# Vision tower on one core: row sums of the expert weights on ACT in the first maxima pass, a rewritten output stage, and the fold of the second attention's weights moved

## The chip, the core and the metric

One core of one Trainium2 chip. Its engines are PE (matmul, with PEld for its weight loads), DVE (vector), ACT (scalar functions), POOL and SP; here SP only issues DMAs, and POOL also issues the indirect ones. The metric is the device time of one execution in microseconds (us).

## What is computed

Eight images of 3 x 64 x 64 become 2048 tokens of 192 numbers (16 tiles of 128 tokens) and go through two layers, each an attention and a block of experts, all with residuals. Layer 0's attention is fake-quantised to 8 bits at every step:

```python
def fake_quant(x):
    scale = max(max(abs(x)), 1e-8) / 127
    return clip(round(x / scale), -127, 127) * scale
# layer 0, attention: 12 heads of 16, 8 images of 256 tokens
scores = fake_quant(q @ k.T / 4)          # q, k, v are quantised too
attn = fake_quant(softmax(scores))
ctx = fake_quant(attn @ v)
y = ctx @ fake_quant(w_out).T
r = fake_quant(y) + fake_quant(x)
rn = (r - r.mean(tokens)) / sqrt(r.var(tokens) + 1e-5)
h = h + fake_quant(rn)
# layer 0, experts: 8 experts, two per token, D = 192, FF = 768
h = h + top-2 mixture of gelu(norm(h) @ w1[e]) @ w2[e]
# layer 1, attention: products of weights can be formed ahead
q = norm(h) @ W_attn[q] @ P_q             # k and v alike, DK = 96
h = h + causal_softmax(q, k) @ v @ W_back @ W_proj + b_proj
# layer 1, experts: 8 with biases, two per token, and a shared one
```

Each `scale` is a maximum over a whole tensor, so the next operation waits for the last element. The program multiplies the expert weights as pairs of 16-bit halves, and needs a power of two per weight matrix before it can split them; the row sums of the title (sums of absolute values, which bound the maximum) are for that scale.

## The kernel before, in words

The program is a sequence of blocks. In a block each engine runs its own list of instructions, ordered by semaphores (`wait_ge`, `then_inc`); at a block's end all engines meet at a barrier. After attention 0, and after the experts of layer 0, `reuse_semaphores` (L86) clears the semaphores (a POOL instruction) and adds one more barrier, L92.

`Weigher` (L98) brings expert weights in by SP, a piece per matrix and expert: 128 x 1536 numbers of the first matrix (768 KB) or 128 x 1152 of the second (576 KB). `total` (L130) sums a piece's rows on ACT, `weigh` and `weigh_turn` (L155) take its maximum on DVE, `offer` (L162) reduces over experts on DVE, `reduce` (L169) is an all-reduce over partitions on POOL, `scales` makes the powers of two on DVE with four small operations. A wait in `load` keeps a place from being overwritten before it was weighed.

Attention 0, after its projections, runs these stages:
- **First maxima pass** (L711 to L771). PE multiplies q and k for 24 tiles of four heads (`score`, L717); DVE takes each tile's maximum (L762), two tiles of PSUM in turn. SP loads the heads of the next images (`load_heads`, L469, once per three tiles). POOL rounds x and v meanwhile. After tile 24, DVE reduces the 24 maxima (L765), POOL all-reduces, and DVE makes the score scale. ACT has no work in it.
- **Second pass** (to L835). PE multiplies the same tiles again, DVE quantises them into `v16` (L817), ACT takes exponentials (L805) for the sums of the softmax. `v16` is written here for the first time.
- **Context stage** (L921 to L1037). Four turns of twelve head pairs. PE rebuilds a pair's scaled scores in PSUM (`shift`, L938 and L941), ACT takes the exponential (L992), DVE rounds (L1019), PE multiplies by v (`mix`, L958), with three buffers. At each turn's start DVE copies v (`vnow`); twice a turn it reads the result (`take`, L1005 and L1007). SP loads 16 weight pieces of layer 0, four per turn, and DVE weighs them (L155) between its roundings.
- **Output stage** (L1040 to L1200). DVE rounds the whole context (L1149, L1150), PE transposes it, ACT copies it out (L1115), PE multiplies by `w_out` (L1095), ACT copies `y` (L1120), DVE takes its maxima (L1153). After an all-reduce on POOL, DVE scales `y` (L1164, L1165), adds x (L1166), takes the statistics (L1169), normalises (L1178) and takes the maximum (L1181). After a second all-reduce, DVE rounds half of the result (L1187 and the next) and ACT the other (L1129, L1132); PE transposes both back (L1106); DVE adds tile by tile to `h` (L1191) with that tile's statistics (L1195). ACT sums the 16 pieces of layer 1's experts in the gaps, and the stage ends with `offer`, `reduce`, `scales`.

The second block of `experts` (L1712) runs 23 groups of tokens: POOL gathers rows by token (L1733), PE multiplies up and down, DVE and ACT do the activation, and POOL adds the results into memory (`add`, L1741). POOL's last two waits are for the last two adds to have landed. In layer 0, SP loads the weights of attention 1 at the block's start, and `h` from memory at its end (four loads, `back`). L1714 is the block's end.

Attention 1's first block starts with the **fold**: PE multiplies `wa` by `pm` and `wb` by `wp` (L2241, L2246), DVE takes the maximum of the products, POOL all-reduces it, DVE makes scales, ACT writes the high 16-bit halves (`wc1`) and three copies of them for each head (`wch`, through `copies` and `triple`), DVE the low halves. Of this, DVE's maxima stand before the statistics of `h` (L2373), and the low halves and copies after the first norms (L2390). PE's turn of the normed rows (L2256) comes next, and its first projection (L2275) waits for both.

## Time and the profile before

| what | value |
|---|---|
| time, median of 3 runs | 1139.86 us (1137.92 to 1142.38) |
| the profiled execution: time, span | 1139.99 us, 1138.2 us |
| PE, PEld busy | 757.2 us (67%), 544.8 us (48%) |
| DVE, ACT, POOL busy | 739.8 us (65%), 610.6 us (54%), 347.2 us (31%) |
| mean granted clock of PE | 0.743 |
| DMA | 102.43 MB, mean 90 GB/s |

Busy shares are means over stages with different limits, so a change is judged in its own stage. Times in the trace count from the span's start. The granted clock is a share of full speed: 0.50 is the lower of PE's two levels, 1.2 GHz, and 1.00 the upper, 2.4 GHz; a stage's figure is a mean.

### The profile page before, as it was taken

What the parts mean: (1) busy time and instruction counts of PE and PEld (TensorE: products, weight loads), DVE (VectorE), ACT (ScalarE), POOL (GpSimd) and SP (SyncE); (2) the same over time, 40 slices, a digit from 0 to 9 for tenths busy, and PEclk for the clock granted to TensorE, in tenths of its full rate; (3) what the DMA queues carried; (4) which work ended last, traced back from release to release, by engine and by line L of the source; (5) the groups of instructions that cost most, each with busy time, mean ns of one, the idle gap of its engine ahead of it and who ended that gap; (6) DMA issues with size and microseconds to landing.
All of it is one profiled execution on the core that took longest, in us unless ns stands there. A gap on an engine that the chain in (4) does not pass through costs nothing. (4 is left out here: it accounts for less than half of the span.)

```text
span 1138.2 us, 20601 instructions
## 1 busy us (share of the span) xinstructions
PE 757.2 (67%) x6943; PEld 544.8 (48%) x6944; DVE 739.8 (65%) x1416; ACT 610.6 (54%) x1125; POOL 347.2 (31%) x259
## 2 busy tenths in 40 slices
PE   4646685441796212039999839773775796999994
PEld 2434342221574102028998624332444465888873
DVE  2159798997798777955444345893877984444431
ACT  1227004999674655415555329663883751666652
POOL 6700450000000000026776433474001201477652
PEclk9759555555787655559999959755557799999998
DMA  3000210000541728622333265480000851233331
GB/s 96 10 1 15 71 34 21 15 14 7 189 157 67 267 101 289 214 54 47 59 59 50 34 207 182 145 332 27 1 2 20 302 193 56 36 56 56 52 47 14
DMA packets 57523, 102.43 MB, mean 90 GB/s; under 512 B 9139, under 2 KB 39167, under 8 KB 57451
## 3 DMA queue, kind: packets, MB, share of 16 engines
q1 hardware_dynamic: 41066, 84.93, 21.6%
q0 software_dynamic: 16384, 16.53, 9.5%
q8 instruction: 46, 0.75, 0.3%
q14 instruction: 27, 0.21, 0.1%
HBM read 74.15 MB, written 27.13 MB: 89 GB/s over the span
## 5 line engine op out<-in xcount | busy, mean ns | idle before, releaser
L1773 PE MATMUL m_pu<-m_xgT,m_w 128*128 128x256 f16 (+1 forms) x1380 | 156.8, 264 | 5.3 <-DVE m_xgT L1880 2.9
L1773 PEld LDWEIGHTS m_pu<-m_xgT,m_w 128*128 x1380 | 127.9, 100 | 28.9 <-issue 8.6
L717 PE MATMUL a_pp<-a_room 16*128 16x256 bf16 x384 | 90.0, 412 | 71.2 <-DVE a_v L817 43.1
L1792 PE MATMUL m_py<-m_w,m_hT 128*128 x1404 | 129.2, 248 | 0.9 <-DVE m_yo L1898 0.7
L1792 PEld LDWEIGHTS m_py<-m_w,m_hT 128*128 128x128 f16 x1404 | 111.2, 98 | 10.6 <-issue 2.3
L1880 DVE COPY m_xgT<-m_px 128x768 f16<-128x768 f16 (+1 forms) x46 | 22.9, 497 | 139.5 <-PE m_px L1763 139.5
L1849 ACT ACTIVATE m_pu<-m_pu,m_b,m_unit 128x256 f32<-128x256 f32 (+1 forms) x138 | 64.0, 505 | 74.4 <-PE m_pu L1773 72.7
L717 PEld LDWEIGHTS a_pp<-a_room 16*128 16x128 bf16 x384 | 48.2, 136 | 112.7 <-DVE a_v L817 53.6
L805 ACT ACTIVATE a_ex<-a_v,a_nb 128x256 bf16<-128x256 f16 x192 | 94.3, 492 | 7.3 <-DVE a_nb L829 7.3
L1888 DVE SCALAR_TENSOR_TENSOR m_hT<-m_pu,m_unit,m_hT 128x512 f16<-128x512 f32 (+1 forms) x138 | 85.8, 663 | 18.7 <-ACT m_hT L1842 18.6
L1733 POOL DMA_INDIRECT m_xg<-xn_d,m_token x70 | 69.9, 998 | 42.2 <-PE m_px L1763 22.4
L1842 ACT ACTIVATE m_hT<-m_pu,m_unit 128x512 f16<-128x512 f32 (+1 forms) x138 | 81.1, 631 | 0.0
L1853 ACT ACTIVATE m_pu<-m_pu,m_unit 128x512 f32<-128x512 f32 (+1 forms) x69 | 41.2, 597 | 68.9 <-PE m_pu L1773 68.4
L1741 POOL DMA_INDIRECT out_h<-m_yo,m_token x39 | 62.1, 1592 | 49.3 <-DVE m_yo L1898 38.4
L1741 POOL DMA_INDIRECT h_d<-m_yo,m_token x39 | 62.0, 1591 | 40.3 <-DVE m_yo L1898 25.6
L992 ACT ACTIVATE a_e<-a_pt,a_sc 128x1024 f32<-128x1024 f32 x48 | 52.0, 1113 | 14.5 <-PE a_pt L941 8.9
L817 DVE TENSOR_SCALAR a_v<-a_pp,a_sc 128x2048 f16<-128x2048 f32 x24 | 56.4, 2350 | 2.4 <-PE a_pp L717 2.4
L2120 POOL TENSOR_TENSOR hv_parts<-hv_raw,hv_parts 128x1536 f16<-128x1536 f32 (+1 forms) x16 | 43.6, 2731 | 43.2 <-ACT hv_raw L2115 34.7
L762 DVE TENSOR_REDUCE a_mxs<-a_pp 128x1 f32<-128x2048 f32 x24 | 52.8, 2280 | 1.8 <-PE a_pp L717 1.8
L2668 DVE SCALAR_TENSOR_TENSOR a_hl<-a_e,a_hl 128x1152 f16<-128x1152 f32 x32 | 42.5, 1356 | 11.5 <-ACT a_hl L2646 11.2
L1303 POOL DMA_INDIRECT m_xg<-xn_d,m_token x8 | 8.1, 1006 | 135.8 <-DVE m_token L1677 134.0
L1898 DVE TENSOR_SCALAR m_yo<-m_py,m_share 128x192 f32<-128x192 f32 x78 | 29.6, 414 | 25.6 <-PE m_py L1792 25.6
(402 smaller groups left out, 1659.6 us busy)
## 6 DMA issues: line engine op xcount, KB each, us to landing
a_room<-in_m_w SPq DMA_DIRECT2D x12, 768.0 KB, 4.5
a_room<-in_m_w SPq DMA_DIRECT2D x12, 576.0 KB, 5.2
m_stage<-in_m_w SPq DMA_DIRECT2D x8, 768.0 KB, 5.6
hv_raw<-in_m_w SPq DMA_DIRECT2D x8, 768.0 KB, 6.4
w1h_d<-hv_parts SPq DMA_DIRECT2D x8, 768.0 KB, 4.0
m_w<-w1h_d SPq DMA_DIRECT2D x8, 768.0 KB, 8.8
m_stage<-in_m_w SPq DMA_DIRECT2D x8, 576.0 KB, 6.2
hv_raw<-in_m_w SPq DMA_DIRECT2D x8, 576.0 KB, 6.3
```

The costliest lines, as they stand in the source:

```text
L717: last = nc.tensor.matmul(pp[:, n % 2, j, qt * S:(qt + 1) * S], qkb[:, k % 2, h, qt * P:(qt + 1) * P], qkb[:, k % 2, H + h, :], start=True ...
L762: v.tensor_reduce(mxs[:, n:n + 1], pp[:, n % 2], AX.XY, ALU.max, apply_absolute_value=True).then_inc(read, 1)
L805: last = act.activation(ex[:, n % 2, r], v16t[:, n, r, :], ACT.Exp, bias=nbt[:, n, r:r + 1], scale=scale, accum_out=sumst[:, n, r:r + 1])
L817: v.tensor_scalar(v16t[:, n], pp[:, n % 2].rearrange("p j (t q) -> p (j t) q", q=S), col["f_s"], HALF, ALU.mult, ALU.add).then_inc(read, 1)
L992: act.activation(e[:, j], pt[:, j], ACT.Exp, scale=col["s_s"]).then_inc(raised[j], 1)
L1733: pool.indirect_dma_start(xg[:, m % 2, j, :], None, xn_d, bass.IndirectOffsetOnAxis(ap=token[:, n:n + 1], axis=0)).then_inc(got[m % 2], 16)
L1741: pool.indirect_dma_start(total_d, bass.IndirectOffsetOnAxis(ap=token[:, n:n + 1], axis=0), yo[:, m % 2, j, :], None, compute_op=ALU.add). ...
L1773: last = nc.tensor.matmul(pu[:, u, q // 2, (q % 2) * w:(q % 2 + 1) * w], w1e[:, wpart, tail * FF + q * P:tail * FF + (q + 1) * P], xgT[:, ...
L1792: last = nc.tensor.matmul(py[:, j * D:(j + 1) * D], hT[:, u, hpart, q * w + j * P:q * w + (j + 1) * P], w2e[:, wpart, q * D:(q + 1) * D], ...
L1842: act.activation(hT[:, u, 0, n * 2 * w:(n + 1) * 2 * w], pu[:, u, n, 0:2 * w], ACT.Identity, scale=unit[:, 1:2]).then_inc(hhigh, 1)
L1849: act.activation(pu[:, u, n, q * w:(q + 1) * w], pu[:, u, n, q * w:(q + 1) * w], ACT.Relu, bias=b1[:, bass.ds(e * FC + 2 * n + q, 1)], sca ...
L1888: last = v.scalar_tensor_tensor(hT[:, u, 1, third], pu[:, u, n, 0:2 * w], unit[:, 1:2], hT[:, u, 0, third], ALU.mult, ALU.subtract)
```

## The change

The line numbers below are those of before.

- **First maxima pass.** SP loads 32 weight pieces, of both layers' experts, into eight places that lie in `v16`: four ahead of everything, then four behind each load of heads, each waiting for its place's sum. ACT sums them with `total`. DVE does `offer` before the last tile, POOL `reduce` ahead of the score maximum's all-reduce, DVE `scales` behind the reduction of the 24 maxima.
- **Context stage.** SP's loads, the 16 weighings on DVE, `offer`, POOL's `reduce` and `scales` go.
- **Output stage.** DVE rounds the context in four groups; PE starts with the first and takes transposes and products in turn; DVE takes two of the four copies out of PSUM from ACT (`y_peak` is the maximum of one part of `y`, as before). ACT scales half of `y`. The residual's addition is fused with the last scaling and gives the row sums (`accum_out`); ACT sums the squares of the deviations, DVE subtracts the mean into `dy` and takes its maximum, which is multiplied by the reciprocal deviation. The final rounding is halved by tokens: the first half of both channels on DVE, the second on ACT. Tiles are added to `h` in pairs. The 16 sums on ACT and the closing `offer`, `reduce`, `scales` go.
- **Semaphores.** `reuse_semaphores` becomes `close`, which issues nothing, and a `retire` in a later block's place: POOL clears the semaphores of one part while the next part has begun. It stands ahead of the second block of experts' front part and ahead of the score block of attention 1.
- **Fold.** It moves from attention 1's first block to the end of the second block of layer 0's experts, as class `Folded` with the same operations: POOL clears `wch` at that block's start and all-reduces behind its last add; PE, ACT and DVE fold behind their last group. `wch` and `wc1` lie in the room of `rhot`, a table of the experts' front block. Attention 1's DVE begins with the statistics of `h`.

```diff
+def close(self):
+    self.done, self.sems = self.sems, []
...
+def retire(self):
+    self.nc.clear_and_free_semaphores(self.done)
+    self.done = []
...
+spare = v16[:].rearrange("p b h k s -> p (b h k s)").bitcast(F32)
+weigher = Weigher(c, a, "a0n", 0, 4, s2, places=[spare[:, 2 * FF * n:2 * FF * (n + 1)]
+                                                 for n in range(8)])
+PIECES = 4 * E
...
+weigher.load(sp, 0, 4)
 for k in range(2, B + 2):
     sp.wait_ge(scored, 3 * (k - 1))
     load_heads(sp, k)
+    weigher.load(sp, 4 * (k - 1), min(4 * k, PIECES))
...
+@block.scalar
+def _(act):
+    for n in range(PIECES):
+        weigher.total(act, n)
...
+weigher.reduce(pool)
 pool.wait_ge(peaked, 1)
 pool.partition_all_reduce(peak[:, 5:6], top[:, 5:6], P, RMAX).then_inc(reduced, 1)
...
     dve.wait_ge(scored, n + 1)
     v.tensor_reduce(mxs[:, n:n + 1], pp[:, n % 2], AX.XY, ALU.max,
                     apply_absolute_value=True).then_inc(read, 1)
+    if n == TILES - 2:
+        weigher.offer(dve)
 dve.wait_ge(read, TILES)
 v.tensor_reduce(top[:, 5:6], mxs[:], AX.X, ALU.max).then_inc(peaked, 1)
+weigher.scales(dve, link)
...
-@block.sync
-def _(sp):
-    weigher.load_turn(sp, 0)
-    with sp.Fori(1, B // 2) as i:
-        weigher.load_turn(sp, i)
...
-if n % 3 == 1:
-    weigher.weigh_turn(dve, i, n // 3)
 if n == 9:
     take(i, 0)
...
-weigher.offer(dve)
-weigher.scales(dve, Chain(dve, link_sem).link)
 dve.wait_ge(reduced, 1)
...
-@block.sync
-def _(sp):
-    weigher.load(sp, 0, 2)
-    sp.wait_ge(rounded, 1)
-    weigher.load(sp, 2)
...
+def turn_context(g):
+    pe.wait_ge(rounded, g + 1)
     if g >= 2:
         pe.wait_ge(kept, g - 1)
...
+def project(g):
+    if g < 2:
+        pe.wait_ge(kept, g + 1)
+    else:
+        pe.wait_ge(taken, g - 1)
...
-pe.wait_ge(rdone, 1)
-pe.wait_ge(lifted, 2)
+turn_context(0)
+turn_context(1)
+project(0)
+turn_context(2)
+project(1)
+turn_context(3)
+project(2)
+project(3)
 for g in range(4):
-    if g >= 2:
-        pe.wait_ge(added, 4 * (g - 1))
+    if g < 2:
+        pe.wait_ge(rdone, 1)
+    else:
+        pe.wait_ge(raised, 3)
+        pe.wait_ge(added, 2 * (g - 1))
...
+    act.activation(cT[:, :, g * 512:(g + 1) * 512],
+                   pb[0:DC, g, :].rearrange("p (k t) -> p k t", k=2), ACT.Copy)\
+       .then_inc(kept, 1)
+for b in range(8):
+    keep(b)
+act.wait_ge(scaled, 1)
+act.activation(y[:, 1], y[:, 1], ACT.Identity, bias=magic[:, 0:1],
+               scale=col["f_y"][0:DC]).then_inc(lifted, 1)
+act.wait_ge(lifted, 1)
+act.activation(y[:, 1], y[:, 1], ACT.Identity, bias=magic[:, 1:2]).then_inc(lifted, 1)
+for k in range(2):
+    act.wait_ge(middled, k + 1)
+    act.wait_ge(squared, k)
+    act.activation(squares, y[:, k], ACT.Square, bias=mean[:, 1, k:k + 1],
+                   accum_out=sq[:, k:k + 1]).then_inc(squared, 1)
 act.wait_ge(spread, 1)
 act.activation(rt[:], rs[:], ACT.Sqrt).then_inc(rooted, 1)
-for n in range(8, 11):
-    weigher.total(act, n)
 act.wait_ge(inverted, 1)
-act.activation(y[:, 1], y[:, 1], ACT.Identity, bias=magic[:, 0:1],
-               scale=col["i_r"][0:DC]).then_inc(lifted, 1)
-act.wait_ge(lifted, 1)
-act.activation(ri[:, 1], y[:, 1], ACT.Identity, bias=magic[:, 1:2]).then_inc(lifted, 1)
-for n in range(11, 16):
-    weigher.total(act, n)
+for k in range(2):
+    act.activation(dy[:, k, EARLY:T], dy[:, k, EARLY:T], ACT.Identity, bias=magic[:, 0:1],
+                   scale=rt[:, k:k + 1]).then_inc(raised, 1)
+act.wait_ge(raised, 2)
+act.activation(ri[:, :, EARLY:T], dy[:, :, EARLY:T], ACT.Identity, bias=magic[:, 1:2])\
+   .then_inc(raised, 1)
...
+for g in range(4):
+    group = slice(4 * g, 4 * g + 4)
+    link(v.tensor_scalar(ctx0[:, group], ctx0[:, group], col["f_c"], MAGIC, ALU.mult, ALU.add))
+    v.tensor_scalar(ci[:, group], ctx0[:, group], MAGIC, None, ALU.subtract)\
+     .then_inc(rounded, 1)
...
+for g in range(2, 4):
+    dve.wait_ge(turned, g + 1)
+    v.tensor_copy(cT[:, :, g * 512:(g + 1) * 512],
+                  pb[0:DC, g % 2, :].rearrange("p (k t) -> p k t", k=2)).then_inc(taken, 1)
+    y_peak(2 * g - 4)
+    y_peak(2 * g - 3)
+for b in range(4, 8):
+    last = y_peak(b)
...
+v.tensor_tensor(col["f_y"], col["f_y"], col["u_y"], ALU.mult).then_inc(scaled, 1)
+dve.wait_ge(scaled, 1)
+link(v.tensor_scalar(y[:, 0], y[:, 0], col["f_y"][0:DC], MAGIC, ALU.mult, ALU.add))
+link(v.tensor_scalar(y[:, 0], y[:, 0], MAGIC, None, ALU.subtract))
 for k in range(2):
-    for n in range(4):
-        last = v.bn_stats(st[:, k, n, :], y[:, k, n * 512:(n + 1) * 512])
+    if k:
+        dve.wait_ge(lifted, 2)
+    v.scalar_tensor_tensor(y[:, k], y[:, k], col["s_y"][0:DC], xnT[:, k], ALU.mult, ALU.add,
+                           accum_out=rsums[:, k:k + 1]).then_inc(summed, 1)
+    dve.wait_ge(summed, k + 1)
+    v.tensor_scalar(mean[:, 0, k:k + 1], rsums[:, k:k + 1], 1.0 / T, None, ALU.mult)
+    v.tensor_scalar(mean[:, 1, k:k + 1], rsums[:, k:k + 1], -1.0 / T, None, ALU.mult)\
+     .then_inc(middled, 1)
+for k in range(2):
+    dve.wait_ge(middled, k + 1)
+    last = v.tensor_scalar(dy[:, k], y[:, k], mean[:, 0, k:k + 1], None, ALU.subtract)
 link(last)
 for k in range(2):
-    last = v.bn_aggr(mv[:, k, :], st[:, k].rearrange("p n s -> p (n s)"))
+    last = v.tensor_reduce(far[:, k:k + 1], dy[:, k], AX.X, ALU.max, apply_absolute_value=True)
 link(last)
-v.tensor_scalar(rs[:], mv[:, :, 1], EPS, None, ALU.add).then_inc(spread, 1)
+dve.wait_ge(squared, 2)
+v.tensor_scalar(rs[:], sq[:], 1.0 / T, EPS, ALU.mult, ALU.add).then_inc(spread, 1)
...
+link(v.tensor_tensor(far[:], far[:], rs[:], ALU.mult))
+v.tensor_reduce(top[0:DC, 0:1], far[:], AX.X, ALU.max).then_inc(peaked, 1)
...
+link(v.reciprocal(col["i_r"], col["s_r"]))
+v.tensor_scalar(rt[:], rs[:], col["i_r"][0:DC], None, ALU.mult).then_inc(inverted, 1)
...
+for k in range(2):
+    last = v.tensor_scalar(dy[:, k, 0:EARLY], dy[:, k, 0:EARLY], rt[:, k:k + 1], MAGIC,
+                           ALU.mult, ALU.add)
+link(last)
+v.tensor_scalar(ri[:, :, 0:EARLY], dy[:, :, 0:EARLY], MAGIC, None, ALU.subtract)\
+ .then_inc(rdone, 1)
+for n in range(NT // 2):
+    g, j = n // 2, 2 * (n % 2)
+    pair = slice(2 * n, 2 * n + 2)
+    dve.wait_ge(back, g + 1)
+    v.scalar_tensor_tensor(c.h[:, pair, :], pb[:, g % 2, j * D:(j + 2) * D]
+                           .rearrange("p (t d) -> p t d", t=2), col["s_r"], c.h[:, pair, :],
+                           ALU.mult, ALU.add).then_inc(added, 1)
+    if n >= 1:
+        dve.wait_ge(added, n)
+        for t in (2 * n - 2, 2 * n - 1):
+            v.bn_stats(c.stats[:, t, :], c.h[:, t, :])
+dve.wait_ge(added, NT // 2)
+for t in (NT - 2, NT - 1):
+    last = v.bn_stats(c.stats[:, t, :], c.h[:, t, :])
+last.then_inc(measured, 1)
...
+pq = pu[:, MAXT % 2]
+if following:
+    following.signals()
...
+if following:
+    following.load(sp)
     for m in (MAXT - 2, MAXT - 1):
         sp.wait_ge(stored[m % 2], moved(m // 2, m % 2))
     for i in range(4):
...
+if following:
+    following.clear(pool)
 for m in range(MAXT):
     if m + 2 < MAXT:
         gather(m + 2)
...
 add(MAXT - 1)
+if following:
+    following.reduce(pool)
 for m in (MAXT - 2, MAXT - 1):
     pool.wait_ge(stored[m % 2], moved(m // 2, m % 2))
...
+if following:
+    following.fold(pe, pq)
...
+def clear(self, pool):
+    pool.memset(self.wch, 0.0).then_inc(self.cleared, 1)
+def fold(self, pe, pq):
+    pe.wait_ge(self.loaded, self.COUNT)
...
+def high(self, act, pq):
+    act.wait_ge(self.folded, 3)
+    act.activation(self.wo[0:DK, :], pq[0:DK, 2, 0:D], ACT.Copy).then_inc(self.wfolded, 1)
+    act.wait_ge(self.wscaled, 1)
...
+def reduce(self, pool):
+    pool.wait_ge(self.wpeaked, 1)
+    pool.partition_all_reduce(self.wscale, self.top[:, 2:3], P, bass.bass_isa.ReduceOp.max)\
+        .then_inc(self.wreduced, 1)
...
+                           apply_absolute_value=True)
+link(last)
+v.tensor_reduce(self.top[:, 2:3], self.top[:, 0:2], AX.X, ALU.max).then_inc(self.wpeaked, 1)
+dve.wait_ge(self.wreduced, 1)
...
+for m in range(2):
+    dve.wait_ge(self.whigh, m + 1)
+    v.scalar_tensor_tensor(self.wc1[0:DC + m, 1, m, :], pq[0:DC + m, m, 0:3 * DK], wscale[0:DC + m],
+                           self.wc1[0:DC + m, 0, m, :], ALU.mult, ALU.subtract).then_inc(self.wlow, 1)
+dve.wait_ge(self.cleared, 1)
...
+dve.wait_ge(self.copied, 4)
...
-pool.memset(wch[:], 0.0).then_inc(cleared, 1)
-pool.wait_ge(cleared, 1)
 pool.memset(xs[DC:DC + 1, 0, 1, :], XS).then_inc(cleared, 1)
+pool.memset(xs[DC:DC + 1, 1, 1, :], 0.0).then_inc(cleared, 1)
 pool.wait_ge(cleared, 2)
-pool.memset(xs[DC:DC + 1, 1, 1, :], 0.0).then_inc(cleared, 1)
+pool.memset(vp[:, :, :, VW - 1:VW], 1.0).then_inc(cleared, 1)
 pool.wait_ge(cleared, 3)
...
     turn_rows(g)
-pe.wait_ge(wfolded, 1)
-pe.wait_ge(copied, 4)
-pe.wait_ge(cleared, 3)
+pe.wait_ge(cleared, 2)
 project(0)
...
 def _(dve):
     v = nc.vector
     link = Chain(dve, chain).link
-    link(v.memset(top[:], 0.0))
-    for m in range(2):
...
-c.reuse_semaphores()
+c.close()
 back = [c.lasting(f"back{i}") for i in range(4)]
 with ExitStack() as held:
-    weights, load, count = attention1_weights(c, a, held)
-    experts(c, a, scratch, 0, scratch["h"], None, load, count, back)
-    c.reuse_semaphores()
+    weights = Folded(c, a, held)
+    experts(c, a, scratch, 0, scratch["h"], None, weights, back)
+    c.close()
     halves = attention1(c, a, scratch, weights, back)
 experts(c, a, scratch, 1, out, halves)
 c.reuse_semaphores(last=True)
```

## Rows read from the trace of the kernel before

**Rows 1.** Busy time by stage: window, length, busy time (instructions) of five engines, clock, DMA.

```profile
121.70:178.60 56.90, 44.99 (x192) 24.16 (x192) 53.78 (x31) 0.00 (x0) 28.95 (x5) 0.50 0.11 28
292.30:366.90 74.60, 63.31 (x864) 47.20 (x864) 63.26 (x94) 53.30 (x49) 0.69 (x2) 0.84 0.43 149
366.90:424.80 57.90, 10.44 (x80) 7.22 (x80) 45.06 (x84) 34.63 (x48) 1.08 (x3) 0.56 0.51 191
```

**Rows 2.** Timeline of ACT in the output stage: start, duration, instruction.

```profile
399.03 1.47 ACT L130 ACTIVATE a_room<-a_room 128x1536 f32<-128x1536 f32 x1
```

**Rows 3.** First maxima pass: DVE's first and last timeline rows, its tiles as a group.

```profile
121.80 0.06 DVE L759 MEMSET a_half<- 128x1 f32 x1 [4.30 <-PEq L498]
...
L762 DVE TENSOR_REDUCE a_mxs<-a_pp 128x1 f32<-128x2048 f32 x24 | 52.8, 2280 | 1.8 <-PE a_pp L717 1.8
...
176.54 0.18 DVE L765 TENSOR_REDUCE a_top<-a_mxs 128x1 f32<-128x24 f32 x1
```

**Rows 4.** Busy time of two stretches with much DMA, columns as in rows 1.

```profile
450.00:456.00 6.00, 0.00 (x0) 0.00 (x0) 1.81 (x2) 2.79 (x2) 0.00 (x0) 0.50 1.00 410
...
740.00:760.00 20.00, 16.92 (x142) 6.37 (x140) 20.00 (x24) 14.90 (x11) 13.84 (x6) 0.50 0.98 376
```

**Rows 5.** DMA issues, output stage: count, size of one, us from issue to landing.

```profile
a_ctx<-in_m_w SPq DMA_DIRECT2D x1, 768.0 KB, 4.4
```

**Rows 6.** Groups by line, context stage: busy, mean ns, idle time before and releasers.

```profile
L992 ACT ACTIVATE a_e<-a_pt,a_sc 128x1024 f32<-128x1024 f32 x48 | 52.0, 1113 | 14.5 <-PE a_pt L941 8.9 <-DVE a_at L1019 5.3
...
L155 DVE TENSOR_REDUCE peaks<-a_room 128x1536 f32 (+3 forms) x16 | 24.7, 1547 | 0.0
```

**Rows 7.** Timeline of ACT, context stage; in brackets idle time and releaser.

```profile
297.31 12.92 ACT L992 ACTIVATE a_e<-a_pt,a_sc 128x1024 f32<-128x1024 f32 x12 [0.17 <-PE a_pt L941]
...
313.21 1.11 ACT L992 ACTIVATE a_e<-a_pt,a_sc 128x1024 f32<-128x1024 f32 x1 [1.34 <-DVE a_at L1019]
...
359.16 1.11 ACT L992 ACTIVATE a_e<-a_pt,a_sc 128x1024 f32<-128x1024 f32 x1
```

**Rows 8.** Timeline of DVE, output stage and the start of the next.

```profile
366.99 0.06 DVE L1140 MEMSET a_magics<- 96x1 f32 x1 [0.56 <-PEq L921]
...
368.13 1.82 DVE L1149 TENSOR_SCALAR a_ctx<-a_ctx,a_sc 128x3072 f32<-128x3072 f32 x1
...
384.20 2.35 DVE L1164 TENSOR_SCALAR a_y<-a_y,a_sc 96x4096 f32<-96x4096 f32 x1
...
388.97 4.42 DVE L1166 TENSOR_TENSOR a_y<-a_y,a_xnT 96x4096 f32<-96x4096 f32 x1
...
401.98 4.42 DVE L1181 TENSOR_REDUCE a_top<-a_y 96x1 f32<-96x4096 f32 x1
...
407.27 1.28 DVE L1187 TENSOR_SCALAR a_y<-a_y,a_sc 96x2048 f32<-96x2048 f32 x1
...
421.74 0.15 DVE L162 TENSOR_REDUCE peak<-peaks 128x2 f32<-128x16 f32 x1
...
424.88 1.17 DVE L1496 BATCH_NORM_AGGREGATE m_mean<-stats 128x2 f32<-128x6 f32 x16 [1.74 <-PEq L92]
```

**Rows 9.** Timeline of PE, output stage.

```profile
411.54 1.44 PE L1106 MATMUL a_pb<-identb,a_room 96*128 96x96 bf16 x16 [31.84 <-ACT a_room L1132]
```

**Rows 10.** Timeline from layer 0's last add to attention 1's first projection.

```profile
656.43 1.55 POOL L1741 DMA_INDIRECT h_d<-m_yo,m_token  x1 [2.67 <-DMA h_d<-m_yo,m_token]
...
672.05 4.25 DVE L2373 BATCH_NORM_STATS2 a_st<-h 128x6 f32<-128x192 f32 x16
...
683.61 7.95 PE L2275 MATMUL a_pq<-a_xs,a_wch 96*128 96x512 f16 x36 [0.90 <-DVE a_xs L2395]
```

**Rows 11.** Line 1714, the block's end: duration ns, first and last start.

```profile
L1714 POOLq DRAIN  x1: 6097/6097/6097, 660.2 to 660.2; - x1
```

**Rows 12.** DMA issues around that block's end, columns as in rows 5.

```profile
h<-h_d SPq DMA_DIRECT2D x4, 384.0 KB, 4.5
```

**Rows 13.** Timeline of POOL at the end of the tokenisation.

```profile
62.32 0.37 POOL L216 PARTITION_ALL_REDUCE a_peak<-a_top  x1 [5.93 <-issue]
```

More of the change, by code:

```diff
@@ L1112, in _, with keep @@
                     def _(act):
-                        for g in range(4):
-                            act.wait_ge(turned, g + 1)
-                            act.activation(cT[:, :, g * 512:(g + 1) * 512],
-                                           pb[0:DC, g % 2, :].rearrange("p (k t) -> p k t", k=2), ACT.Copy)\
-                               .then_inc(kept, 1)
-                        for b in range(8):
+                        def keep(b):
                             act.wait_ge(multiplied, b + 1)
@@ L1349, in split_low @@
                 nc.vector.scalar_tensor_tensor(lo, src, scale, hi, ALU.mult, ALU.subtract).then_inc(low, 1)
+            if not layer:
+                c.retire()
             with nc.Block() as block:
@@ L1695, in experts @@
             py = c.ps(f"{L}_py", [P, 512], F32, s1)
[L1696 to L1697 removed]
+            xturned, xkept, upped, acted, hhigh, out = (
+                c.sem(f"{L}f_{n}") for n in ("xturned", "xkept", "upped", "acted", "hhigh", "out"))
             lowered, downed, stored = ((c.sem(f"{L}f_{n}0"), c.sem(f"{L}f_{n}1"))
@@ L1919, in _ @@
                         step(m // 2, m % 2)
+                    if following:
+                        following.low(dve, pq)
 class Shared:
@@ L2161, in attention1 @@
         cx = c.sb("a1_cx", [P, NT, H, HD1], F32, s)
-        wsc = c.sb("a1_wsc", [P, 4], F32, s)
-        wscale, wunscale, vscale, sscale = (wsc[:, i:i + 1] for i in range(4))
         halves = Halves(c, a, scratch, s)
```

262 lines of the change are left out of this document (109 added, 153 removed).

## The prediction

> **What bounds the kernel now.** I read the busy time by stage first [rows 1]. No engine bounds the whole: each stage between two barriers has its own limit, and the change touches four stages. In the first maxima pass DVE is busy 53.8 of 56.9 us, ACT not at all, and the DMA engines 0.11 of the time. In the context stage PE and DVE are both busy 63 of 74.6 us. In the output stage DVE is busy 45 of 57.9 us, nearly all of it one serial chain. Then come the groups by line and each engine's instructions in order of time, to see in what order a stage ends, and last the stretch from the end of layer 0's experts to layer 1's first projection, where compute engines sit idle before a barrier.
>
> **First maxima pass: 32 row sums are added.** ACT has nothing to do here, and a piece costs it 1.47 us at most plus an accumulator read [rows 2], so 32 pieces need under 47 us. That hides under the pass. The loads do not. Sixteen pairs of 786,432 and 589,824 bytes are 22.0 MB, and SP queues four pieces behind each load of heads, one such group every three tiles. The pass lasts from 121.8 to the reduce that ends at 176.72 [rows 3]. Saturated stretches move 410 GB/s in one case, 376 in another [rows 4]; I take 400, so 55.0 us. The eight head loads of the pass now take 0.11 of 56.9 us, 0.78 us each; seven stand ahead of the last piece, 5.5 us. A 768 KB piece on a quiet queue lands 4.4 us after issue [rows 5], of which 1.9 is its data at 410, so 2.5 us is latency. The last piece lands at 121.8 + 2.5 + 55.0 + 5.5 = 184.8. ACT ends 1.4 us later, and then DVE, which waits for all 32 sums before its last tile, still has the small maximum (0.2), the last tile (2.28 [rows 3]) and the 0.18 us reduce: 188.9 against 176.72, and 0.2 more for the four scale operations that now stand before the score scale. **+12 us.** Queued behind that wait on DVE are the last tile and the score scale, and all engines wait for these at the barrier. Head loads also come later behind the pieces; that is inside the DMA sum, since PE and DVE would otherwise be through first. Bounds: 410 GB/s with the heads hidden gives +5, 376 gives +16. The Trainium skill's page DMA: Bandwidth & Descriptors, section Where 436 GB/s comes from, says that loads from HBM are held to about 358 GB/s for one core; the sum by it would be 6.5 us later, 1130. The 410 row speaks against it.
>
> **Context stage: 16 weighings leave DVE.** They are 24.7 us of DVE [rows 6]. DVE falls to about 39 us, so PE (63 busy) and ACT (48 exponentials, 52.0) are left as the limits. ACT runs twelve in 12.92 us where nothing holds it; at a turn of the loop it stands, 1.34 us in the row shown [rows 7]. All its idle time is 14.5 us, 8.9 for PE and 5.3 for DVE's rounding [rows 6]. What stays at each turn: the last rounding, PE's last mix, two reads of the context (0.55 each) and the copies of V must still go by before the next rounding; of about 3 us, ACT's three buffers cover all but one. The start (1.4) stays too. I leave half of the idle time: 7 us gained (between 5, if only the waits for DVE go, and 13). The tail from the end of the last exponential, 360.27, to the next stage at 366.99 [rows 7, 8] is 6.7 us; without a weighing in it and without the second all-reduce and four scale operations it is about 3.6, 3 more. **-10 us**, bounds -7 and -16. The 64.6 us then left are about PE's busy time of now, so more than this needs a better granted clock than the 0.84 of the stage [rows 1]. SP's 16 loads and POOL's all-reduce go with it; they hid nothing and delayed nothing.
>
> **Output stage.** Rounding in four groups lets PE start after a quarter of the first two operations, 1.0 instead of 3.6 us [rows 8]; the rest of that pipe keeps its length, as DVE takes two of the four copies from ACT: -2.5. Between the y scale and the second maximum, from 384.20 to 406.40, 22.2 us go [rows 8]. The new chain there: two half passes of scaling (1.2 each, half of 2.35), two sums with the residual that also give the row sums, two subtractions of the mean (1.3 each), two maxima (2.2 each, half of 4.42), small operations and the square root, 2.2 together. No operation of the trace shows that fused sum; a plain addition of two float32 tiles costs 2.2 for half of it [rows 8], and I take 2.3 (bounds 2.2 and, if its speed is halved, 4.4). Sum: 2.4 + 4.6 + 2.6 + 4.4 + 2.2 = 16.2, so -6.0. ACT's half of y (two operations, 4 us) ends before DVE needs it at 5.2, and its squares run under DVE's subtractions and maxima, with three us to spare. Quantising r: PE's transposes wait today for ACT's last result, at 411.54 [rows 9], 4.3 us after the scale is there at 407.27 [rows 8]; DVE's early half is ready after 2.7, one small operation more: -1.2. Adding tiles in pairs saves eight fixed costs, -1.0. Then the closing maximum, all-reduce and four scale operations go, and the semaphore clear with its barrier: today 3.1 us lie between that maximum and the next stage [rows 8], a plain block end costs 0.6 [first row of rows 8]: -2.5. **-13 us**, bounds -8 and -15. The 16 row sums that leave ACT here were hidden, except that the closing steps waited for them.
>
> **Fold moved under the end of layer 0's experts.** Today DVE's statistics start at 672.05 and the first projection at 683.61 [rows 10], after a barrier that POOL's drain holds until 666.3 [rows 11] and PE's fold. The four loads of h are issued as that drain begins and land 4.5 us later [rows 12], so the data is not the limit. Moved, PE folds from 654 on, and DVE's maxima are done by about 659. Then POOL must all-reduce behind its last scatter, which ends at 657.98 [rows 10]. The one all-reduce of the trace that follows indirect transfers without a block end between started 5.93 us after the last of them [rows 13]. By that row it ends at 664.3; DVE's scales, ACT's high halves and copies and DVE's low halves take about 3.3 more, and the barrier is passed at 668.0, no sooner than now. But statistics then start at once, 4 us earlier than 672.05, and the low halves (1.4 us of DVE, ahead of the projection today) are gone. **-5.4 us.** Bounds: if the all-reduce starts at once and the drain is short, the block ends with SP's loads and the gain is 10; if POOL pays both its 5.9 and the 6.1 us drain, 2.5. POOL's clearing of the weight tile now stands before its third gather, which has several us to spare; the two later semaphore clears run on POOL alone, under other work.
>
> **The sum.** +12 - 10 - 13 - 5.4 = -16.4. The profiled execution took 1139.99 us (span 1138.2), practically the median of 1139.86, so 1123.6.
>
> **The rivals.** (a) *The loads keep up* and the fold hides whole: first pass +6, fold -10, 1113. For it: the 410 GB/s row; against it: the queue must also carry the heads, and the only all-reduce behind indirect transfers was late. (b) *The fused sums run at half speed*: 2.1 us more for each of two, 1128. For it: both sources are float32 in SBUF and the row sum is a third stream; against it: no row. The Trainium skill's page Vector Engine (DVE) Microarchitecture Reference, section Points that are easy to get wrong, says this of that form of instruction. (c) *Context stage is PE's*: the turns of the loop still let PE idle and its clock fall, the gain is 4, 1130. For it: PE's 63 us; against: DVE's 5.3 and its part in the turns. (d) *POOL pays twice* in the fold, 1126.5. (e) *Slower*: the first pass is starved. If pieces and heads together get under 308 GB/s (22.0 MB in 55.0 + 16.4 us), the first pass eats every gain; at 270 the result is 1150. For it: heads are many small rows, and SP's waits for sums stand between them; against it: both saturated rows are well above.
>
> **Chances.** Forecast 0.46, (a) 0.13, (b) 0.11, (c) 0.13, (d) 0.08, (e) 0.09. Half a per cent (5.7 us) is about what a measurement of this kernel can tell from no change. Faster by more: the forecast and (a) to (d), less a third of (c), 0.87; within: that third and a part of (e), 0.06; slower: the rest of (e), 0.07. The range 1111 to 1133 leaves out (e) and the outer tenth of the others.
>
> **What would show it.** The first pass: ACT sums 1.5 us each, DMA busy over 0.9, DVE waiting about 8 us before its last tile, and the second pass about 12 us later than now. Context stage about 10 us shorter with single gaps of ACT at the turns. Output stage 45 us long, its two fused sums 2.3 us each. The all-reduce of the fold 6 us behind the last scatter, the next block at the same distance from it as now, and statistics at once. It would be wrong if DMA moves under 310 GB/s in the first pass, or if the fused sums take over 4 us.

## The result, and the profile after

The changed kernel takes **1148.62 us** (median of 27 runs, 1143.35 to 1161.43); the kernel before takes 1139.86 beside it. The ratio is **1.0084, interval 1.0064 to 1.0103**: slower by 0.84%, where 1123.6 was predicted. The profiled execution took 1150.01 us, its span 1148.2, which is 10.0 more than before.

Lengths of the stages from barrier to barrier, in us:

| stage | before | after | difference | predicted |
|---|---|---|---|---|
| first maxima pass | 56.9 | 88.3 | +31.4 | +12 |
| context | 74.6 | 69.3 | -5.3 | -10 |
| output, with the block end behind it | 57.9 | 45.3 | -12.6 | -13 |
| loop of layer 0's experts and attention 1's first block | 221.2 | 214.3 | -6.9 | -5.4 |
| front part of layer 1's experts | 87.2 | 90.7 | +3.5 | 0 |

The other stages differ by 1.1 at most. The output stage and the fold did about what they were to do, the context stage half of it; the first pass lost more than all three gained.

**The stages of after**, columns as in [rows 1], with which the first three compare: first pass, context, output.

```profile
121.50:209.70 88.20, 43.80 (x192) 25.03 (x192) 55.15 (x36) 44.93 (x64) 29.33 (x6) 0.50 0.87 268
323.40:392.70 69.30, 61.74 (x864) 46.47 (x864) 41.13 (x73) 53.22 (x49) 0.35 (x1) 0.87 0.01 2
392.70:438.00 45.30, 12.42 (x80) 8.47 (x80) 39.16 (x81) 20.61 (x21) 0.74 (x2) 0.54 0.00 1
```

In the first pass PE and DVE do the same work as before; ACT has 45 us of sums, far from a bound. The DMA engines are busy 0.87 of the time and yet move only 268 GB/s. That pair of numbers is the case: busy engines, few bytes.

**First pass, DVE**, answering [rows 3]: the three tiles around the first long wait, the reduction of the sums' maxima, the reduction of the 24 maxima.

```profile
147.13 6.69 DVE L764 TENSOR_REDUCE a_mxs<-a_pp 128x1 f32<-128x2048 f32 x3 [3.43 <-PE a_pp L707]
...
205.09 0.18 DVE L152 TENSOR_REDUCE peak<-peaks 128x4 f32<-128x32 f32 x1 [13.87 <-ACT a_v L140]
...
207.51 0.18 DVE L769 TENSOR_REDUCE a_top<-a_mxs 128x1 f32<-128x24 f32 x1
```

DVE stands 13.87 us for ACT's last sum, and the last reduction comes at 207.51 where it came at 176.54. **ACT in the same pass**, its first and last piece:

```profile
125.91 1.48 ACT L140 ACTIVATE a_v<-a_v 128x1536 f32<-128x1536 f32 x1 [12.67 <-DMA a_v<-in_m_w]
...
204.87 0.19 ACT L140 ACTIVATION_READ_ACCUMULATOR a_v<-a_v 128x1 f32 x1
```

A sum costs 1.48 and 0.19, as [rows 2] said. ACT waits for data, so the bytes have to be looked at by time. **DMA of after from 120 to 200 us**, in forty slices of 2 us: busy share in tenths, and GB/s.

```profile
DMA  1599999999999998999999998999999999999822
GB/s 65 169 410 405 401 144 246 389 416 332 117 330 404 415 219 193 383 415 383 121 315 391 400 285 146 383 392 399 165 254 388 392 335 149 351 402 395 156 75 76
```

Between loads of heads the pieces move at 383 to 416 GB/s, about as taken. Every fourth or fifth slice, mostly with a neighbour, falls, down to between 117 and 193: there are seven such dips, as many as loads of heads among the pieces, each 192 KB in rows of 512 B for 16 partitions, and the engines are as busy in the dip as beside it. At the end there is something else, **the stretch 195 to 203 of after**, columns as in [rows 1]:

```profile
195.00:203.00 8.00, 0.00 (x0) 0.00 (x0) 0.00 (x0) 4.23 (x7) 0.00 (x0) 0.50 0.24 62
```

A share of 0.24 of 16 engines is four engines' worth of work, at 62 GB/s, while ACT still waits for its last pieces: what is left is on a part of the engines, which had fallen up to eight us behind the others. The 0.5 MB moved here need not all be pieces: an eighth load of heads was issued at 191.0, behind the last piece, and nothing moves from 204 us on.

**Context, a turn of the loop.** ACT's exponentials as a group (answers to [rows 6]); then PE at the turn; then DVE at the turn.

```profile
L988 ACT ACTIVATE a_e<-a_pt,a_sc 128x1024 f32<-128x1024 f32 x48 | 51.9, 1113 | 12.4 <-PE a_pt L938 8.3 <-DVE a_at L1015 3.7
```

```profile
340.86 0.39 PE L938 MATMUL a_pt<-ident,a_v 128*128 128x128 f16 x4
...
343.78 0.35 PE L955 MATMUL a_pc<-a_vnow,a_at 128*128 128x16 bf16 x8 [1.44 <-DVE a_at L1015]
...
345.64 0.64 PE L938 MATMUL a_pt<-ident,a_v 128*128 128x128 f16 x4
```

```profile
341.57 0.56 DVE L1001 TENSOR_REDUCE a_mxc<-a_pc 128x1 f32<-128x384 f32 x1 [1.71 <-PE a_pc L955]
...
342.51 0.42 DVE L1009 COPY a_vnow<-a_vi 128x384 bf16 x2
342.85 2.56 DVE L1015 TENSOR_SCALAR a_at<-a_e 128x1024 bf16<-128x1024 f32 x4
```

At the turn DVE waits for PE's last mix (1.71), reads the result, copies v, and only then rounds; PE, which needs the rounded pair, stands 1.44 us. Then its rebuild matmuls take 0.64 instead of 0.39. **Two windows of that loop**, just before the turn and just after it:

```profile
328.50:341.70 13.20, 13.20 (x221) 10.32 (x220) 8.32 (x14) 13.14 (x13) 0.00 (x0) 1.00 0.01 2
343.50:351.50 8.00, 7.72 (x82) 5.62 (x83) 3.99 (x7) 4.95 (x5) 0.00 (x0) 0.59 0.01 2
```

The granted clock is 1.00 (2.4 GHz) while PE runs without a gap, and 0.59 on the mean of the eight us behind the gap, so most of them at 1.2 GHz. How much is the gap and how much the clock, the late read below shows.

**Output stage, DVE**, answering [rows 8]: start, first y scale, a fused sum, the maxima, the last small maximum, the rounding, the next stage.

```profile
394.01 0.62 DVE L1163 TENSOR_SCALAR a_ctx<-a_ctx,a_sc 128x768 f32<-128x768 f32 x1
...
408.77 1.28 DVE L1189 TENSOR_SCALAR a_y<-a_y,a_sc 96x2048 f32<-96x2048 f32 x1
...
411.35 2.35 DVE L1194 SCALAR_TENSOR_TENSOR a_y<-a_y,a_sc,a_xnT 96x2048 f32<-96x2048 f32 x1
...
418.89 4.47 DVE L1205 TENSOR_REDUCE a_far<-a_v 96x1 f32<-96x2048 f32 x2
...
424.22 0.15 DVE L1212 TENSOR_REDUCE a_top<-a_far 96x1 f32<-96x2 f32 x1
...
425.51 1.41 DVE L1219 TENSOR_SCALAR a_v<-a_v,a_rt 96x1024 f32<-96x1024 f32 x2
...
438.09 1.17 DVE L1538 BATCH_NORM_AGGREGATE m_mean<-stats 128x2 f32<-128x6 f32 x16 [0.54 <-PEq L1056]
```

The fused sum takes 2.35 us. From the y scale to the end of the two large maxima are 14.6 us (408.77 to 423.36). The chain now ends with one small maximum more, at 424.37, 15.6 us behind the y scale, where it took 22.2 before.

**The moved fold**, answering [rows 10, 11]: last add, all-reduce, the block's end (here one of two instances), statistics, first projection.

```profile
668.38 1.55 POOL L1785 DMA_INDIRECT h_d<-m_yo,m_token  x1 [2.96 <-issue]
669.40 0.90 POOL L2267 PARTITION_ALL_REDUCE a_wsc<-a_top  x1
...
L1759 POOLq DRAIN  x2: 6095/6096/6097, 672.2 to 1140.5; - x2
...
678.59 4.26 DVE L2475 BATCH_NORM_STATS2 a_st<-h 128x6 f32<-128x192 f32 x16 [5.52 <-PEq L1759]
...
688.99 8.30 PE L2396 MATMUL a_pq<-a_xs,a_room 96*128 96x512 f16 x36
```

From last add to first projection 20.6 us, 27.2 before. The all-reduce follows the last add at once, but POOL's drain of 6.1 us still sets the block's end, at the same distance from the last add as before.

### The profile page after: what moved, and what is told of

Its sections match the earlier page's. It is cut to its first block and busy times, and to the rows that moved or that the text cites. A ratio compares the mean times of both kernels' runs of the same rounds, so it can differ in the third digit from the quotient of the medians.

```text
span 1148.2 us, 20550 instructions
## 1 busy us (share of the span) xinstructions
PE 759.3 (66%) x6943; PEld 545.9 (48%) x6944; DVE 714.6 (62%) x1397; ACT 641.4 (56%) x1162; POOL 346.6 (30%) x258
## 3 DMA queue, kind: packets, MB, share of 16 engines
q1 hardware_dynamic: 41066, 84.93, 22.2%
## 5 line engine op out<-in xcount | busy, mean ns | idle before, releaser
L140 ACT ACTIVATE a_v<-a_v 128x1536 f32<-128x1536 f32 (+1 forms) x32 | 42.3, 1321 | 46.9 <-DMA a_v<-in_m_w 46.6
L988 ACT ACTIVATE a_e<-a_pt,a_sc 128x1024 f32<-128x1024 f32 x48 | 51.9, 1113 | 12.4 <-PE a_pt L938 8.3
```

Of the source, the lines that this page charges most:

```text
L988: act.activation(e[:, j], pt[:, j], ACT.Exp, scale=col["s_s"]).then_inc(raised[j], 1)
```

## The experiments

### Why the first pass is slow: three kernels on the reloads

Theory: the loads of heads take far longer than their share of the busy time, since they are small rows for few partitions. Rival: something in the pieces' own path, and the heads cost their predicted 5.5 us in all. Within the theory, two causes: the rows are small (512 B), or they land in 16 partitions only. The measure is the end of ACT's last sum, 205.06 in after (204.87 + 0.19).

**One head per reload.** The loop of SP loads 1 of 24 head rows and counts it for the whole.

```diff
-    load_heads(sp, k)
+    sp.dma_start(qkb[:, k % 2, 0:1], qk_d[:, 0:1, (k % B) * S:(k % B + 1) * S])
```

> The changed kernel, in which each reload of heads in the first maxima pass fetches one head row of 24 (16 rows of 512 bytes in place of 384), so the scores of later images come from older heads; pieces, waits and sums are the same. Theory 1: a reload of heads among the pieces costs the queue about 3 us (9.85 us per round, less 2.75 MB at about 405 GB/s) where alone it cost 0.78. Then the last sum ends at 181 to 185 us of the span instead of 205.1, the pass is about 20 us shorter, and the span is about 1128 us. Rival 2: the pieces are held by SP, which waits for the sums to free one of eight places, or by the memory. Then the last sum stays at 198 us or later.

1126.56 us (one run; before beside it 1141.17). DMA in 120 to 200 us, and the last sum:

```profile
GB/s 74 203 400 376 403 327 342 389 412 417 421 413 410 417 416 407 414 409 419 411 406 416 403 411 418 410 412 416 326 41 0 0 0 8 0 0 98 0 0 0
```

```profile
180.76 0.19 ACT L140 ACTIVATION_READ_ACCUMULATOR a_v<-a_v 128x1 f32 x1
```

One shallow dip (327), no tail, and the last sum ends 24.1 us sooner. Seven loads stand ahead of the last piece; shared among these, it is 3.4 us for each, not 0.78. The eighth load, behind the last piece, became small as well, and no run leaves it alone out: if it delays the last pieces, a part of the 24.1 is its. The first pass is 64.2 us long, 24.1 shorter than in after. How much a last sum moves by chance shows in the kernel with the late read below, whose first pass is that of after: there it ends at 205.51.

**The same rows, spread over 128 partitions.** As many rows of 512 B and as many bytes, but into all partitions.

```diff
-    load_heads(sp, k)
+    sp.dma_start(spread_rows[:, k - 2], scratch["qk"].rearrange("(r p) t -> p r t", p=P)
+                 [:, :, (k % B) * S:(k % B + 1) * S])
```

> The changed kernel, in which the reloads of heads in the first maxima pass fetch the same 384 rows of 512 bytes from the same places in memory, but into 128 partitions (three rows each) of a spare place instead of 16 partitions, so later scores come from older heads. If the number and size of the packets make a reload dear (theory 1a), the last sum stays near 205 us. If the sixteen partitions that all rows go to make it dear (theory 1b), a reload falls to about 0.8 us and the last sum ends at 185 to 190 us. Rival 2 (places or memory) expects 198 us or later as well.

1133.02 us. DMA in 120 to 200 us, and the last sum:

```profile
GB/s 169 101 418 394 401 281 325 406 408 402 403 419 396 395 408 423 382 404 408 408 387 412 418 397 381 416 419 381 406 419 401 193 4 0 0 8 0 0 29 69
```

```profile
185.46 0.19 ACT L140 ACTIVATION_READ_ACCUMULATOR a_v<-a_v 128x1 f32 x1
```

No tail either. The last sum ends at 185.65, 4.7 us behind the kernel with one head: 0.67 us for each of seven. That is about the 0.78 of the prediction, for a load that the kernel doesn't make. Small rows as such are not the cause.

**Long rows, the same 16 partitions.** 192 KB in 16 runs of 12,288 B.

```diff
-    load_heads(sp, k)
+    sp.dma_start(qkb[:, k % 2].rearrange("d h t -> d (h t)"),
+                 scratch["qk"].rearrange("(d r) t -> d (r t)", d=HD0)
+                 [:, (k % B) * 2 * H * S:(k % B + 1) * 2 * H * S])
```

> The changed kernel, in which the reloads of heads in the first maxima pass bring the same 192 KB into the same 16 partitions, but as one run of 12,288 bytes for each partition in memory instead of 24 rows of 512 bytes, so the heads are not those of the image. Theory 1a (many small packets): the last sum ends at 185 to 190 us. Theory 1b (the sixteen partitions): it stays near 205 us.

1148.77 us. DMA in 120 to 200 us, and the last sum:

```profile
GB/s 77 166 411 370 433 150 279 406 416 310 168 356 424 429 118 329 372 409 288 197 398 376 424 114 330 403 379 263 228 382 389 411 101 351 405 371 211 84 75 73
```

```profile
202.23 0.19 ACT L140 ACTIVATION_READ_ACCUMULATOR a_v<-a_v 128x1 f32 x1
```

Dips and tail as in after, and the last sum 21.5 us behind the kernel with one head, 3.1 for each load. So it is the 16 partitions; the size of the rows is worth about 0.4 us of the 3.4.

### Why the context stage gained half: the late read

Theory: at a turn DVE's reads and copies stand ahead of its rounding, PE idles, and its clock falls. The edit reads the second half's result and renews v behind the third rounding of the next turn, and the first half's behind the tenth; DVE's four turns are written out for it, which was not tried by itself.

```diff
-    def turn(i):
-        for par in range(2):
-            v.tensor_copy(vnow[:, par], vi[...]).then_inc(copied, 1)
...
+            if n == 2 and i > 0:
+                take(i - 1, 1); renew(i, 1)
             if n == 9:
                 take(i, 0)
+                renew(i + 1, 0)
-        take(i, 1)
```

> The changed kernel with one other order in the context stage: DVE reads the second image's result of a turn (maximum and copy) and copies v for it after the third rounding of the next turn, and copies v for the first image early, so neither stands between two turns; the results are the same. Theory C: in the changed kernel the stage (69.3 us) is set by PE, which idles about 2 us at each turn and then runs at the lower clock for some us. Without the idle time the stage takes 62 to 65 us at a granted clock of 0.93 or more. Rival: the clock falls whatever the turns do, or ACT's exponentials (52 us and the start) and the tail set the stage; then it takes 68 us or more.

1136.25 us (one run): 9.0 less in the context stage than after, and below the 62 to 65 us expected. ACT's exponentials and the stage:

```profile
L988 ACT ACTIVATE a_e<-a_pt,a_sc 128x1024 f32<-128x1024 f32 x48 | 51.5, 1113 | 3.9 <-PE a_pt L938 3.1
```

```profile
323.90:384.20 60.30, 56.35 (x864) 43.17 (x864) 41.33 (x73) 52.83 (x49) 0.35 (x1) 0.95 0.01 2
```

The same matmuls take PE 56.4 us instead of 61.7, at a granted clock of 0.95 instead of 0.87, which is 5.4 of the 9.0 us; PE's idle time in the stage, gaps and ends together, falls from 7.6 to 4.0 us, the other 3.6. ACT's idle time falls from 12.4 to 3.9 and its waits for the rounding are no longer among the causes named. The length also becomes steady: with the late read 60.3 to 61.7 us in five kernels, with the loop of after 65.0 to 73.9 in the five kernels that have it (clock 0.94 to 0.80). So the 9.0 us depend on which execution of the old loop is taken.

### A repair of the first pass, and a version that beats both

**Heads first.** With the late read, the heads of images 2 to 7 are loaded ahead of all pieces, into room of `v16`, and stay there; the reloads for the second pass's first images are not needed any more; the pieces use five places.

```diff
-    weigher.load(sp, 0, 4)
-    for k in range(2, B + 2):
-        sp.wait_ge(scored, 3 * (k - 1))
-        load_heads(sp, k)
-        weigher.load(sp, 4 * (k - 1), min(4 * k, PIECES))
+    for k in range(2, B):
+        sp.dma_start(early[:, k - 2], qk_d[:, :, k * S:(k + 1) * S]).then_inc(all_heads, 16)
+    weigher.load(sp, 0, PIECES)
```

> The changed kernel with the late reads of the context stage, and in the first maxima pass the heads of images 2 to 7 all loaded ahead of the first piece, into the part of v16 that the pieces leave free, so no load of heads stands between pieces; all 32 pieces go through five places. The work is the whole of it. Theory 1b (loads of heads into 16 partitions are dear only while pieces are under way): six loads at 0.78 us, 55 us for the pieces, 2.5 of latency: the last sum ends at about 185 us, the pass takes 66 to 69 us in place of 88.3, and with a context stage of 60 to 62 us the time is 1117 to 1122 us. If a load of heads costs 3 us wherever it stands, the pass takes 80 us or more and the time is 1131 or more. If five places hold the pieces up, the DMA share of the pass falls under 0.8.

1125.56 us (six runs), ratio 0.9880, interval 0.9860 to 0.9899. Faster than before by 1.2%, but above the expectation; the pass is 74.3 us long. Two stretches, the heads alone and then the pieces alone:

```profile
121.50:131.00 9.50, 8.19 (x37) 4.70 (x37) 7.70 (x5) 0.00 (x0) 1.69 (x1) 0.50 1.11 101
151.00:161.00 10.00, 8.74 (x39) 4.73 (x37) 10.00 (x5) 8.19 (x14) 7.18 (x1) 0.50 1.02 414
```

By the busy share (1.11 and 1.02; it can read above 1) the engines are full in both; the heads move at 101 GB/s, the pieces at 414. Six loads of 192 KB at about 98 GB/s are 12 us, 2.0 each. The expectation had them cheaper, and that is its miss.

**Split pieces.** The same, but 24 pieces in this pass and 8 on ACT in the output stage's gaps, as the kernel before had 16 there.

```diff
-    PIECES = 4 * E
+    PIECES = 3 * E
...
+    @block.sync
+    def _(sp):
+        weigher.load(sp)          # output stage, the last 8
```

> As the kernel with the heads first, but only 24 of the 32 pieces are in the first maxima pass; the last 8 (four experts of layer 1) are loaded and summed on ACT in the output stage, four of them behind its last rounding, with their offer, reduction and scales at that stage's end. The work is the whole of it. Theory: 24 pieces and six loads of heads need about 49 us, which the pass of 57 us hides, so the pass takes 57 to 60 us; the output stage takes 46 to 48 in place of 45.3; the time is 1108 to 1114 us. Rival: the sums stand in the way on ACT or DMA contention stretches the pass; then it is no faster than the kernel with all 32 pieces in the pass.

**1115.09 us** (five runs), ratio **0.9768, interval 0.9747 to 0.9789**: it beats both kernels, and lies just above the range expected; the heads took 12 us again. First pass and output stage:

```profile
121.60:182.50 60.90, 44.80 (x192) 24.36 (x192) 54.65 (x36) 32.65 (x48) 29.32 (x6) 0.50 0.91 291
357.20:402.80 45.60, 11.87 (x80) 7.95 (x80) 39.87 (x86) 31.06 (x37) 1.09 (x3) 0.57 0.33 121
```

The pass is 60.9 us long, near DVE's own 54.65 now; the output stage carries eight loads and eight sums in 45.6 us, 0.3 more than after.

**Another queue.** The two kernels above with the six loads of heads issued by ACT, on its own queue beside SP's.

```diff
-    for k in range(2, B):
-        sp.dma_start(early[:, k - 2], ...).then_inc(all_heads, 16)
...
+    for k in range(2, B):         # scalar engine, ahead of the sums
+        act.dma_start(early[:, k - 2], ...).then_inc(all_heads, 16)
```

> The kernel with the heads first and all 32 pieces, in which ACT issues the six loads of heads, so they stand in ACT's queue and the pieces in SP's from the pass's start; nothing else is changed. With both on SP's queue the six loads moved at about 97 GB/s for some 12 us, with the pieces behind them, and the pass took 74.3 us. Theory: it is the order in one queue that makes the pieces wait; from two queues both move at once, and the pass takes 62 to 68 us. Rival: while rows for the 16 partitions are under way they hold up every packet of the same DMA engines whatever the queue; then the pass takes 72 us or more.

> The kernel with 24 pieces in the first maxima pass and 8 in the output stage, with the six loads of heads issued by ACT as in the run beside it; the work is the whole of it. With both on one queue the pass took 60.9 us and the time was 1115.1 us. Theory (two queues move at once): the pass falls to 57 to 58 us and the time to 1111 to 1113 us. Rival (the rows for 16 partitions hold up all packets): no change, 1114 to 1117 us.

With 32 pieces 1125.22 us (one run), the pass 76.9 us against 74.3; with 24 pieces 1128.83 (six runs), ratio 0.9915, interval 0.9895 to 0.9936, the pass 78.7 against 60.9, where even the rival had expected no change. In the first of them, DVE's wait for the heads and the issue of the loads on ACT; then DVE's wait for the heads in the second:

```profile
153.77 37.46 DVE L770 TENSOR_REDUCE a_mxs<-a_pp 128x1 f32<-128x2048 f32 x17 [16.77 <-PE a_pp L711]
...
121.78 12.86 ACTq L742 DMA_DIRECT2D a_v<-qk_d  x6
```

```profile
157.85 37.46 DVE L771 TENSOR_REDUCE a_mxs<-a_pp 128x1 f32<-128x2048 f32 x17 [21.44 <-PE a_pp L711]
```

On one queue DVE stood 0.63 to 0.65 us there. From two queues the six loads landed 19.9 us after issue (median) instead of 8.1, and ACT was busy issuing them for 12.86 us. The pieces gained nothing from it: with 24 of them the last sum ends 58.2 us into the pass, on one queue 56.4. So the 17.8 us of the second kernel are not the pieces: DVE waits 20.8 us longer for the heads, less the 3.0 for which it had waited for the last sum. What is shared is not the queue: the pieces hold up the rows for 16 partitions, and these hold up the pieces beside them; with 32 pieces four more of them were issued from 136.28 on, and yet from 138 to 146 us only 96 to 120 GB/s moved.

**No pieces.** After, without the 32 loads and sums; the four weight scales come from constants.

```diff
-    weigher.load(sp, 0, 4)
...
-    for n in range(PIECES):
-        weigher.total(act, n)
+    for m, bound in enumerate((128.0, 64.0, 1024.0, 256.0)):
+        link(v.memset(c.peaks[:, m, :], bound))
```

> The changed kernel without the 32 pieces: none is loaded or summed, and the scales of the expert weights come from four constants in place of the row sums; the rest of the change is as it was. Theory: the first maxima pass alone turns the change into a loss. Without the pieces it takes 57 us as in the kernel before, and the other three parts show what they are worth by their stages, 24 to 25 us (context 5.3, output 12.6, fold 6.7), so the time is 1114 to 1118 us. Rival: later stages pay as well (the profile showed 3.5 us more in layer 1's experts' front part and 1.1 in its scores); then the time is 1119 us or more.

1113.32 us (four runs), before beside it 1137.79; ratio 0.9788, interval 0.9758 to 0.9818; the time lies just under the range expected. First pass and context stage:

```profile
121.90:179.00 57.10, 44.99 (x192) 24.20 (x192) 54.73 (x40) 0.00 (x0) 29.33 (x6) 0.50 0.11 28
292.80:357.80 65.00, 57.37 (x864) 43.63 (x864) 41.22 (x73) 53.07 (x49) 0.35 (x1) 0.94 0.01 2
```

The pass is as long as before, and the rest of the change is worth 24.5 of the 28.4 us predicted for it. The pieces cost 1148.62 - 1113.32 = 35.3 us by the medians, 33.2 by the differences to the kernel before beside each. By the profiles 31.2 lie in the first pass; another 4.3 stand in the context stage, which is the same code as in after but ran here at a clock of 0.94, as it did at 0.80 to 0.90 in others, and is not a cost of the pieces.

## Why the prediction was wrong

**The step that failed** is in the first pass: "The eight head loads of the pass now take 0.11 of 56.9 us, 0.78 us each; seven stand ahead of the last piece, 5.5 us." The 0.11 was a mean busy share of the 16 engines, 28 GB/s over a pass in which nothing else moved. That is not the time that such a load takes: it is 2.0 us, with nothing else moving beside it. What the pieces lose was measured: 24.1 us, 3.4 for each of the seven. Two parts of it can be seen. At 2.0 us each, seven are 14; the dips of after each lose about that. And at the end of after some engines work on for eight us at 62 GB/s when the others are through, which neither the kernel with one head nor the one with spread rows shows. Why they fall behind, and whether the eighth load, which the prediction put behind the last piece and so at nothing, has a share in it, stays open.

The rule behind the 2.0 us could have been read beforehand. The Trainium skill's page SBUF — State Buffer, section Door 1: The DMA port swizzle, says that a transfer's bandwidth follows the number of SBUF ports that its partitions reach, and that partitions 0 to 15 reach 4 of 16; an estimate by its 436 GB/s for all ports is 109. The runs agree: 96 to 103 GB/s in the slices of the heads alone, 0.67 us instead of 3.4 with the rows spread. By that rule the seven loads would have been 192 KB / 109 GB/s = 1.8 us each, 12.6, the forecast 1131: still faster than before. The lagging engines at the end, some eight us, are not in it.

The other terms of that sum held. The rate of pieces alone was put at 400 GB/s and is 383 to 416; without the head loads the last sum ends at 180.95, and the predicted end without the 5.5 us was 180.7. The sums are hidden. Against the cap of about 358 GB/s for loads from HBM that the Trainium skill's page DMA: Bandwidth & Descriptors, section Where 436 GB/s comes from, gives for one core, the kernel with the heads first shows 414 over ten us: the measurement decides, and the row of 410 spoke rightly.

**Rival (e), 0.09, is what happened**, in its outcome and in half of its mechanism: the pass was starved by the heads, though by their partitions and not by their many small rows, and SP's waits for sums, 12.1 us in all, left the DMA engines no gap: their share stays at 0.9 or near it. 22.0 MB from 124.3 to 203.8 us, when ACT could begin its last sum, are 277 GB/s, under its threshold of 308. That its 1150 at 270 GB/s is so near is luck in part. Its sum leaves out the 5.5 us that the forecast had already given the heads: break-even is 22.0 MB in 76.9 us, 286 GB/s, and 270 gives 1145. The first pass alone, 19.4 us over its forecast, gives 1143; the context stage's 4.7 us and the 3.5 of layer 1's front part bring the rest. What was written against it, that both saturated rows were well above, rested on two stretches without a load of heads.

**Context: -5.3 in place of -10.** The tail gained as said: 6.7 us before, 3.7 now (last exponential ended 389.14, next stage from 392.85). The loop gained 2.3, not 7: ACT's idle time went from 14.5 to 12.4. Half of it was left standing for the turns, but a turn's stop on PE can also lower the clock after it, which was rival (c) and its gain of 4 us. The late read shows the missing part to be at the turns: 9.0 us, 5.4 of them in the busy time of the same matmuls, so by the clock, and 3.6 in PE's idle time. But a stop does not always lower the clock: in the kernel without pieces PE stood 1.45 us at 312.86, and the clock was 0.72 over the six us from 312 on; it stood 1.36 us at 344.19, and the clock stayed at 1.00. So the stage takes 65.0 to 73.9 us with one and the same loop (PE's busy time 57.4 to 66.0), a gain of 0.7 to 9.6 us against the one profile of before, and the -5.3 is one execution of it. What decides whether the clock falls stays open.

**Output: -12.6 for -13.** The fused sum takes 2.35 us (2.3 said; a plain addition 2.21, half of the 4.42 in [rows 8]), so rival (b) falls. The halving that the Trainium skill's page Vector Engine (DVE) Microarchitecture Reference, section Points that are easy to get wrong, gives for this form does not show against the plain addition. By parts: to the first y scale -1.2 (said -2.5), the chain from there to its last maximum -6.6 (said -6.0), the rest -4.8 (said -4.7).

**Fold: -6.9 for -5.4.** Statistics stand 10.2 us behind the last add instead of 15.6, so 5.4 earlier where 4 was said; the lost low halves give 1.2 (said 1.4). One step missed: the all-reduce was put 5.9 us behind the last scatter by [rows 13], which set the barrier at 668.0, and it came at once. POOL's drain then sets the block's end, as before, so the gain is 1.4 us more than said; rival (d) falls.

**Layer 1's front part, +3.5, is not the change's.** Its matmuls are the same, and take PE 69.6 us in place of 66.3; the granted clock is 0.86 in after and 0.90 before, and over the kernels run here the stage is 87.0 to 91.5 us long, with no relation to what they change. Why its clock varies was not tried.

## What to carry to other kernels

Price a load by how long it takes with its destination's partitions, alone, and not by its share of a quiet stretch's busy time; a load into 16 partitions that is free in a quiet queue costs everything that stands behind or beside it as soon as the queue is full. Before filling an idle queue, list what else goes through it: order the narrow loads first or make them wide, and give the bulk to several stages. Where a loop's turn makes PE stop, look at the granted clock behind the gap before counting the gap alone.

## What the runs showed of the hardware

- Loads into 16 partitions moved at about 98 GB/s with the DMA engines' busy share at 1.11; loads into all 128 at 414 with a share of 1.02. The busy share does not tell the two apart.
- Mixed with wide pieces they also left the engines unequally far: 8 us at a share of 0.24. Why the engines fall apart then, and not when the six loads go first, stays open; the eighth load, behind the last piece, may share in it.
- A second queue for the narrow loads gained nothing (76.9 against 74.3 us) and with 24 pieces lost 17.8 us in the first pass, where DVE waited 21.44 us for the heads; the issuing engine was held 12.86 us by six issues (SP, with nothing ahead of them, 2.87).
- The context stage took 65.0 to 73.9 us with one loop in five kernels, at granted clocks of 0.94 to 0.80: a stop of PE of 1.4 us at a turn lowered the clock in some places and not in others. Without the gaps at the turns the clock was 0.94 to 0.95 and the time steady within 1.4 us.
- An all-reduce on POOL started 5.93 us behind the operations before it, indirect transfers, in one place [rows 13], and at once behind such a transfer in another (668.38 and 669.40 in after).
